# Edge scores of a graph layer: each tile with one node block, extra tiles, a ring of row tables, three bfloat16 parts

## What was changed

Each tile is now done once, with the block of nodes of its first edge. For each block of nodes one extra tile is added, the one in which the block begins; where the block begins with the tile's first edge the extra tile's numbers match no row. A new stage, `make_tables`, computes these lists on the chip: target minus block start for each edge, the block of each tile, and for each block its extra tile and the count at which its row table is free. The score loop runs over 98 blocks of 16 tiles in 9 units, the extra tile and then 8 pairs. Row tables lie in a ring of 8 and are loaded once each by SyncE; TensorE reads each tile's table number from a list. Node rows, edge features and their weights are split into three bfloat16 parts instead of two float32r parts, and the node pass shares the split between ScalarE and GpSimd. The store of gathered rows and the loads of a block are issued by ScalarE, and ScalarE copies source and target scores into two more columns of the product that VectorE sums. The gathered rows lie in the buffer `ex`.

The diff, cut to its core (of the score stage mostly the new lines):

```diff
-        hsp = f.sb("hsp", [P, 2, BL, 2, C + H], F32R)
+        hsp = f.sb("hsp", [P, 2, BL, 3, C + H], BF16)
+        rest = f.sb("rest", [P, 2, C + H])
...
-                dve.wait_ge(h_hi_s, m + 1)
-                nc.vector.tensor_tensor(hsp[:, u, b, 1, :], h[:, u, b, 0:C + H], hsp[:, u, b, 0, :].bitcast(F32),
-                                        ALU.subtract).then_inc(h_lo_s, 1)
...
+                    m, w = i * BL + b, (u * BL + b) % 2
+                    pool.wait_ge(h_hi_s, m + 1)
+                    pool.sem_inc(r.pool_hold, 1)
+                    if since(m, 2):
+                        pool.wait_ge(h_lo_s, m - 1)
+                        pool.sem_inc(r.pool_hold, 1)
+                    nc.gpsimd.tensor_tensor(rest[:, w, :], h[:, u, b, 0:C + H], hsp[:, u, b, 0, :],
+                                            ALU.subtract).then_inc(rest_s, 1)
+                    if since(m, 1):
+                        last_part(m - 1, 1 - w, u if b else 1 - u, (b - 1) % BL)
+                    if b == 3 and (not isinstance(i, int) or i < NB - 1):
...
+            def last_part(m, w, u, b):
+                pool.wait_ge(h_mid_s, m + 1)
+                pool.sem_inc(r.pool_hold, 1)
+                nc.gpsimd.tensor_tensor(hsp[:, u, b, 2, :], rest[:, w, :], hsp[:, u, b, 1, :],
+                                        ALU.subtract).then_inc(h_lo_s, 1)
...
+            def middle(m, w, u, b):
+                act.wait_ge(rest_s, m + 1)
+                nc.scalar.copy(hsp[:, u, b, 1, :], rest[:, w, :]).then_inc(h_mid_s, 1)
...
-                    pe.wait_ge(h_lo_s, m - 1)
+                    pe.wait_ge(h_s, m - 1)
...
+def make_tables(nc, t, r, ph):
...
+            sp.dma_start(t["d_loc"].rearrange("(w k n) -> w k n", w=NW, n=P), loc[:, :, :]).then_inc(laid, 16)
+            sp.dma_start(t["d_w0"].rearrange("(w k) -> w k", w=NW), w0[:, :]).then_inc(laid, 16)
...
+            sp.wait_ge(laid, 48)
+            sp.dma_start(ph.w0[:, :], t["d_w0"][None, :]).then_inc(laid, 16)
+            sp.dma_start(ph.num[:, :], t["d_num"][None, :]).then_inc(laid, 16)
...
+            link(V.tensor_scalar(w0[:, :], first[:, :], 7, None, ALU.arith_shift_right))
...
+            V.tensor_tensor(loc[:, :, :], drow[:, :, :], w0f[:, :, None].broadcast_to([NW, G, P]),
+                            ALU.subtract).then_inc(loc_s, 1)
...
+def edge_scores(nc, t, r, ph, al, spare):
...
+        hw = f.sb("hw", [P, RW, 3, CX], BF16)
+        hwx = f.sb("hwx", [P, 2, 3, CX], BF16)
+        dl = f.sb("dl", [P, 2, BW + P], I16)
+        ea = f.sb("ea", [9 * EF, 2, BW + P], BF16)
+        mt = f.sb("mt", [P, 2, W], BF16)
         rel = f.sb("rel", [P, 2, 2 * C])
...
+        pr = f.sb("pr", [P, 2, 2, H, D + 2])
+        red = f.sb("red", [P, 2, GP * H])
+        redx = f.sb("redx", [P, 2, H])
+        ew = f.sb("ew", [9 * EF, C], BF16)
         src = f.sb("src", [P, T], U32)
         sring = f.sb("sring", [P, 2, GP], U32)
...
+        hg = spare[:, 0:RB * GP * CX].rearrange("p (b k c) -> p b k c", b=RB, c=CX)
...
+            sp.dma_start(ew[:, :], t["d_ew"]).then_inc(w_in, 16)
+            for w in range(NW):
+                if w >= RW:
+                    done = sp.value_load(ph.num[0:1, 2 * w + 1:2 * w + 2], min_val=1, max_val=NBL * TL)
+                    sp.wait_ge(hd_s, done)
+                    sp.sem_inc(r.hold, 1)
+                sp.dma_start(hw[:, w % RW, :, :], t["d_hw"][w * P:(w + 1) * P, :].rearrange("p (a c) -> p a c", a=3)
+                             ).then_inc(hw_in, 16)
+                sp.wait_ge(hw_in, 16 * (w + 1))
+                sp.sem_inc(landed, 1)
...
+                    pool.wait_ge(as_s, i * (GP // 2) - (RB - 1) * (GP // 2))
                     pool.sem_inc(r.pool_hold, 1)
                 for j in range(GP):
...
+                    if j == GP // 2 and (not isinstance(i, int) or i < NBL - 1):
                         if since(i, 1):
...
+                            pool.wait_ge(gat[(u - 1) % RB], (turn * 2 + u // RB - (1 if k == 0 else 0)) * (16 * GP) + 16 * GP)
+                            pool.sem_inc(r.pool_hold, 1)
+                        indices(i + 1, (u + 1) % 2)
...
+            nc.vector.memset(al[:, :], 0.0).then_inc(add_s, 1)
+            def onehot(i, u, turn, j):
+                if j < 0:
+                    dve.wait_ge(dl_in[u % 2], LOADED * (turn * RB) + LOADED * (u // 2 + 1))
+                q = i * (BS + 1) + (j + 1)
+                if since(q, 2):
+                    dve.wait_ge(hd_s, i * TL + (-GT if j < 0 else 0 if j == 0 else 1 + (j - 1) * GT))
+                o = BW if j < 0 else j * W
+                n = P if j < 0 else W
+                nc.vector.tensor_scalar(mt[:, (u + j + 1) % 2, 0:n], dl[:, u % 2, o:o + n], r.jcol[:, 0:1], None,
+                                        ALU.is_equal).then_inc(mt_s, 1)
+            def multiply(i, n, m, v):
+                k = 2 if n else 1
+                dve.wait_ge(hd_s, tiles_done(i, n))
+                dve.wait_ge(rel_s, m + 1)
+                if since(m, 2):
+                    dve.wait_ge(red_s, m - 1)
+                nc.vector.tensor_tensor(pr[:, v, 0:k, :, 0:D],
+                                        rel[:, v, 0:k * C].rearrange("p (k h d) -> p k h d", k=k, d=D),
+                                        p_hd[:, v, 0:k, H:CX].rearrange("p k (h d) -> p k h d", d=D), ALU.mult).then_inc(pr_s, 1)
+            def reduce(n, m, v, u):
+                dve.wait_ge(pr_s, m + 1)
+                dve.wait_ge(ad_s, m + 1)
+                if n == 0:
+                    nc.vector.tensor_reduce(redx[:, u % 2, :], pr[:, v, 0, :, 0:D + 1], AX.X, ALU.add).then_inc(red_s, 1)
+                else:
+                    w = red[:, u % 2, (n - 1) * 2 * H:n * 2 * H]
+                    nc.vector.tensor_reduce(w, pr[:, v, :, :, :].rearrange("p k h d -> p (k h) d"), AX.X, ALU.add).then_inc(red_s, 1)
+            def add_extra(i, u):
+                e = dve.value_load(ph.num[0:1, bass.ds(i * 2, 1)], min_val=0, max_val=T - 1)
+                dve.wait_ge(red_s, i * UN + 1)
+                dve.wait_ge(add_s, i * 2 + 1)
                 dve.sem_inc(r.hold, 1)
...
+                sl = al[:, bass.ds(e * H, H)]
+                nc.vector.tensor_tensor(sl, sl, redx[:, u % 2, :], ALU.add).then_inc(add_s, 1)
+            def add_block(i, u):
+                dve.wait_ge(red_s, i * UN + UN)
+                dve.wait_ge(add_s, i * 2 + 2)
+                sl = al[:, bass.ds(i * (GP * H), GP * H)]
                 nc.vector.tensor_tensor(sl, sl, red[:, u % 2, :], ALU.add).then_inc(add_s, 1)
...
+            def body(i, u, turn):
+                for n, m, v in units(i, u):
+                    if n == 0:
+                        onehot(i, u, turn, 0)
+                    elif n % 2:
+                        j = (n + 1) // 2
+                        if j < BS:
+                            onehot(i, u, turn, j)
+                        elif not isinstance(i, int) or i + 1 < NBL:
+                            onehot(i + 1, (u + 1) % U, turn + (u + 1) // U, -1)
+                    multiply(i, n, m, v)
+                    if n == 0:
+                        if since(i, 1):
+                            reduce(UN - 1, m - 1, 1 - v, u - 1)
+                            add_block(i - 1, u - 1)
+                    else:
+                        if n == 1 and since(i, 1):
+                            dve.wait_ge(add_s, i * 2 + 1)
+                        reduce(n - 1, m - 1, 1 - v, u)
+                        if n == 2:
+                            add_extra(i, u)
+            onehot(0, 0, 0, -1)
...
+            def load(i, b):
+                nc.scalar.dma_start(dl[:, b, 0:BW], t["d_loc"][None, bass.ds(i * BW, BW)].broadcast_to([P, BW])).then_inc(dl_in[b], 16)
+                nc.scalar.dma_start(dl[:, b, BW:BW + P], t["d_xloc"][None, bass.ds(i * P, P)].broadcast_to([P, P])).then_inc(dl_in[b], 16)
+                nc.scalar.dma_start(ea[:, b, 0:BW], t["d_ea"][:, bass.ds(i * BW, BW)]).then_inc(dl_in[b], 16)
+                e = act.value_load(ph.num[0:1, bass.ds(i * 2, 1)], min_val=0, max_val=T - 1)
+                nc.scalar.dma_start(ea[:, b, BW:BW + P], t["d_ea"][:, bass.ds(e * P, P)]).then_inc(dl_in[b], 16)
+                nc.scalar.dma_start(hwx[:, b, :, :], rows(t["d_hw"], i).rearrange("p (a c) -> p a c", a=3)).then_inc(dl_in[b], 16)
+            def relu(n, m, v):
+                act.wait_ge(enc_s, m + 1)
+                if since(m, 2):
+                    act.wait_ge(pr_s, m - 1)
+                k = 2 if n else 1
+                nc.scalar.activation(rel[:, v, 0:k * C], p_enc[:, v, 0:k * C], ACT.Relu).then_inc(rel_s, 1)
+            def target(n, m, v):
                 act.wait_ge(pr_s, m + 1)
...
+                k = 2 if n else 1
+                nc.scalar.copy(pr[:, v, 0:k, :, D:D + 1].rearrange("p k h o -> p k (h o)"), p_hd[:, v, 0:k, 0:H]).then_inc(ad_s, 1)
+            def origin(n, m, v, k):
+                if since(m, 2):
```

(109 more changed lines are left out.)

210 lines of the change are left out of this document (108 added, 102 removed).

## What the kernel has to compute

```python
h = (x @ W.T).reshape(n, H, D)
src, dst = (edge_index[0], edge_index[1])
h_src = h[src]
h_dst = h[dst]
alpha = jnp.einsum('ehd,hd->eh', h_src, a_src) + jnp.einsum('ehd,hd->eh', h_dst, a_dst)
enc = jax.nn.relu(edge_attr @ edge_W.T + edge_b).reshape(-1, H, D)
alpha = alpha + jnp.sum(enc * h_dst, axis=-1)
alpha = jnp.where(alpha >= 0, alpha, 0.2 * alpha)
...
out = jax.ops.segment_sum(h_src * attn[..., None], dst, num_segments=n)
```

## Where the time went without the edit

| | |
|---|---|
| median of 3 runs | 5406.76 us (5406.24 to 5410.94) |
| the profiled execution, its own time | 5413.26 us |
| its span in the profile | 5412.0 us |
| TensorE busy (matmul / weight load) | 4493.0 us (83%) / 3443.4 us (64%) |
| VectorE busy | 3983.1 us (74%) |
| ScalarE busy | 1379.7 us (25%) |
| GpSimd busy | 2259.8 us (42%) |
| mean granted TensorE clock | 0.747 |
| moved by DMA | 1068.80 MB, mean 197 GB/s |

### Profiler output for the unedited kernel

How to read it: one execution, slowest core, us unless ns; L and a number is a source line. 1 busy time by engine, 2 the same in 40 slices (tenths; PEclk the granted TensorE clock), 3 DMA queues, 4 the chain that set the end, 5 groups by cost and what they waited for, 6 DMA issues and landing times. The chain is left out here.

```text
span 5412.0 us, 95402 instructions
## 1 busy us (share of the span) xinstructions
PE 4493.0 (83%) x17934; PEld 3443.4 (64%) x17934; DVE 3983.1 (74%) x8790; ACT 1379.7 (25%) x3891; POOL 2259.8 (42%) x2668
## 2 busy tenths in 40 slices
PE   4997995777888899999999804888888886699999
PEld 3665784556666666767776602566666665588888
DVE  4665894666677777778777768899999999644544
ACT  2332342222333333333333302000000001222222
POOL 1221785777777777777777040000000004312222
PEclk9998997555555555555555555999999996599999
DMA  5656453888898999999999411766665554311111
GB/s 191 218 196 228 148 159 115 284 286 299 291 300 300 305 307 305 311 306 314 311 311 301 113 28 54 208 202 201 185 183 173 167 160 135 120 35 39 37 37 37
DMA packets 460354, 1068.80 MB, mean 197 GB/s; under 512 B 62289, under 2 KB 256366, under 8 KB 447230
## 3 DMA queue, kind: packets, MB, share of 16 engines
q1 hardware_dynamic: 370910, 644.05, 38.8%
q0 software_dynamic: 89376, 423.99, 22.6%
HBM read 729.41 MB, written 338.40 MB: 197 GB/s over the span
## 5 line engine op out<-in xcount | busy, mean ns | idle before, releaser
L958 POOL DMA_INDIRECT score_hg<-d_h,score_sring x1568 | 1499.2, 956 | 463.8 <-issue 437.1
L1071 PE MATMUL score_p_hd<-score_hw,score_mt 128*128 128x264 f32 x3936 | 1228.6, 463 | 0.0
L1342 PE MATMUL sum_p_o<-sum_x,sum_mm 128*128 128x264 f32 x3936 | 998.2, 397 | 185.8 <-DVE sum_x L1312 146.8
L1071 PEld LDWEIGHTS score_p_hd<-score_hw,score_mt 128*128 128x128 f32 x3936 | 925.6, 320 | 222.5 <-issue 180.5
L1063 PE MATMUL score_p_enc<-score_ew,score_ea 12*128 12x256 f32 x1968 | 778.0, 494 | 295.9 <-DVE score_mt L974 262.1
L1342 PEld LDWEIGHTS sum_p_o<-sum_x,sum_mm 128*128 128x128 f32 x3936 | 709.2, 190 | 474.8 <-issue 377.9
L1063 PEld LDWEIGHTS score_p_enc<-score_ew,score_ea 12*128 12x128 f32 x1968 | 489.2, 307 | 538.8 <-issue 538.8
L1043 ACT ACTIVATE score_rel<-score_p_enc 128x512 f32<-128x512 f32 x984 | 587.7, 597 | 889.0 <-PE score_p_enc L1063 716.8
L1001 DVE TENSOR_TENSOR score_pr<-score_rel,score_p_hd 128x512 f32<-128x512 f32 x984 | 670.4, 681 | 27.4 <-PE score_p_hd L1071 12.7
L1016 DVE TENSOR_REDUCE score_red<-score_pr 128x16 f32<-128x512 f32 x984 | 625.8, 677 | 0.2 <-issue 0.2
L1451 POOL TENSOR_TENSOR acc_acc<-acc_acc,edge_ex 128x256 f32 (+1 forms) x98 | 78.6, 833 | 1310.2 <-DMA edge_ex<-d_x 1310.2
(11 more groups left out here) (215 smaller groups left out, 4710.4 us busy)
## 6 DMA issues: line engine op xcount, KB each, us to landing
d_g<-score_hg POOLq DMA_DIRECT2D x98, 2112.0 KB
sum_hg<-d_g SPq DMA_DIRECT2D x392, 528.0 KB, 3.7
score_hw<-d_hw SPq DMA_DIRECT2D x492, 264.0 KB
score_dstb<-in_dst_row SPq DMA_DIRECT2D x492, 128.0 KB
d_hw<-node_hsp SPq DMA_DIRECT2D x14, 1848.0 KB, 6.4
score_hg<-d_h,score_sring POOLq DMA_INDIRECT x1568
node_x<-in_x SPq DMA_DIRECT2D x16, 896.0 KB, 5.8
d_h<-node_h SPq DMA_DIRECT2D x14, 924.0 KB, 8.7
```

The source lines that it names most:

```text
L958: nc.gpsimd.indirect_dma_start(hg[:, k, j, :], None, t["d_h"][:, :], bass.IndirectOffsetOnAxis(sring[:, u % 2, j:j + 1], 0)).then_inc(gat[ ...
L1071: last = nc.tensor.matmul(p_hd[:, p, k, 0:CX], mt[:, u, e], hw[:, u, part, :], start=(part == 0), stop=(part == 1))
L1342: last = nc.tensor.matmul(p_o[:, u, 0:CX], mm[:, v, k, :], x[:, v, k, :], start=(k == 0), stop=(k == GT - 1))
```

## Forecast, written ahead of the run

GpSimd's gathers were taken to bound the score stage, about 20.1 us per block. The sum was 5407 - 88 - 80 + 35 + 15 + 50 = 5339; predicted 5335 us, range 5265 to 5480.

## Timing with the edit

The kernel now needs 11.1% more time.

| | before | after |
|---|---|---|
| median | 5406.5 us (4 runs) | 6002.91 us (4 runs, 6000.53 to 6012.44) |
| ratio after / before | | 1.1105 (95% interval 1.1086 to 1.1124) |
| span of the profiled execution | 5412.0 us | 6011.1 us |
| first instruction of the score stage on GpSimd | 910.00 us | 959.18 us |
| first load of the softmax stage | 3078.70 us | 3671.94 us |

Of the 599 us between the spans, 49 lie ahead of the score stage, 544 in it and 6 behind it. The page of the kernel after: busy time of the engines, then TensorE's busy share, the granted clock and the DMA share in 40 slices.

A forecast was written before the change was run, and what follows sets the result against it.

The forecast's parts named there:

- Gathers as the floor, 20.1 us per block: Score stage, GpSimd: the gathers stay and become the floor, about 20.1 us per block of 16 tiles.
- Row products of a pair, estimated at 1.3 to 1.4 us: Score stage, TensorE: six bfloat16 products take 1.3 to 1.4 us, so 8.5 pairs take 16 to 18 us per block.
- Store and copy off GpSimd, and the tail gone, 168 us: Score stage: moving gathered-row store and score copy off GpSimd saves 88 us; TensorE's tail after the last gather shrinks about 80.
- The table stage and the longer split, 50 us: Ahead of the first gather: table stage adds about 35 us; longer chain of splits at the start about 15 us.
- 0.5 us per block for register reads and for loads behind the store: Score stage: TensorE's per-tile register read and wait, plus loads queued behind ScalarE's 2.1 MB store, add 50 us in all.
- The strongest way to slower: register reads that add 0.5 us per tile, 5540 us: Score stage, TensorE: reads not overlapping products add 0.5 us per tile at half clock, about 5540 us; slower had chance 0.25.
- A loop of 23 us closed by store and loads in one ring: Score stage, ScalarE's ring: store and loads close a 23 us loop per block, about 5540 us; slower had chance 0.25.
- Room for GpSimd in the node pass: Node pass: it gives GpSimd work, but room was counted on there; no size was given.

## Looking back

### Why the prediction was wrong

The change was slower because TensorE's own instruction stream sets the pace of the score loop. For each tile it reads the table number into a register, waits on a semaphore against it, and takes the addresses of three products from it. In the trace this row of instructions takes 1.32 us per tile where nothing slows it, while the tile's three products take 0.66 us at half clock (six take 1.50 us, three 0.84), so it cannot hide behind them. With all of it taken out and the products left as they are, the kernel took 5314.3 us instead of 6002.91. With one read, wait and address per pair of tiles it took 5489.21 us. With the unused read alone it took 5505.07 us, with read and wait 5576.19, with read and address 5825.66. The Trainium skill says in "Perfetto Trace Analysis", section "Sequencer-only Instruction (DRAIN, etc)", that the sequencer takes up the next instruction only after such an instruction has waited, run and pushed its update. By that rule a row of them adds up, and these traces agree: each register instruction of a tile starts after the one before has ended, and gaps of about 0.4 to 0.5 us stand ahead of the second tile's products where its address hangs on the read and the read takes its usual 0.30 us.

- **Gathers as the floor, 20.1 us per block.** Nearly right as a floor: with the register work taken out, blocks took 20.6 us, against 21.0 before. It was not what paced this kernel, whose blocks took 27.4 us.
- **Row products of a pair, estimated at 1.3 to 1.4 us.** A little short: the group of six takes 1.50 us by the measure by which the four f32 products take 1.25. The conclusion drawn from it was right as far as products go: a pair takes 1.97 us with its feature products, so 8.5 pairs take 16.7 us per block, inside the 16 to 18 that were summed and under the gathers. What it left out is everything in TensorE's stream that is not a product.
- **Store and copy off GpSimd, and the tail gone, 168 us.** The mechanisms were there but gave nothing, as GpSimd came to wait for TensorE. Without the register work the score stage took 133 us less than before (2036.0 us against 2168.7), and the kernel came out 84 us under before, with the 50 us of new work ahead included.
- **The table stage and the longer split, 50 us.** Right: the score stage began 49.2 us later. The split put 13 us of that ahead of the node pass (51.4 us before, 64.6 after) and the table stage about 33 ahead of the first gather.
- **0.5 us per block for register reads and for loads behind the store.** This is the term that failed. Measured, the register work cost 689 us, or 7.0 us per block. The prediction let the read and the wait of each tile hide behind the products. It did not add up what the stream issues for one tile, the address of each product included, and set that sum (1.32 us) against the products of one tile (0.66 us).
- **The strongest way to slower: register reads that add 0.5 us per tile, 5540 us.** The right mechanism with a wrong size, and it was given as the less likely outcome. Even its own price was summed too low. 5540 us fits the other cause named with it, a loop of 23 us per block; for the reads, 16 tiles at 0.5 us are 8 us on top of 16 to 18, which is 24 to 26 us per block, and over 98 blocks 180 to 380 us more than the 2169 us that the stage took before, or 5640 to 5840 us with the 50 us ahead of it. The rest came from a larger hold per tile, and part of it from reads held up by the store: above the usual 0.30 us the reads add up to 202 us, and to 39 us with a quarter of the store's bytes, where the kernel took 5888.5 us.
- **A loop of 23 us closed by store and loads in one ring.** It did not bind: without register work, and with the same store and loads in the same ring, blocks took 20.6 us.
- **Room for GpSimd in the node pass.** Right: the pass took 470.0 us, against 469.2 before.

### What to carry to other kernels

Before putting a read of a register on the busiest engine, add up every instruction that its stream issues for one tile, those that work out the products' addresses included, and compare that time with the products of one tile, not with the whole block. Work out tile numbers once for a larger group, or choose them so that the address is known when the program is built; here one read per pair instead of one per tile took 514 us off. When an engine's busy share falls and its idle time is marked issue, look at what its stream carries between its products.

### What the runs showed of the hardware

- A register read on TensorE took 0.30 us (median of 1568) and held the stream for 0.75 us with the instructions around it. An unused one is nearly free while products are queued ahead of it: the group of six stays at 1.50 us. The Trainium skill gives TensorE a queue of 64 in "TensorE: Matmul & The Clock Gate" (table at the top); that the stream can run ahead of its products agrees with this trace.
- With an address taken from a register, an instruction of 46 ns stands ahead of each product's weight load. With read and address a tile holds the stream for 1.25 us and the tiles of a pair stand about as far apart, of which 0.66 us are products.
- A read on TensorE takes longer just after a large store is issued: 0.66, 0.92 and 1.19 us on average in the first, second and third 2 us after the issue of 2.1 MB, and 0.30 us from 10 us on. With the DMA engines busy at 1.00 tiles stood 1.77 to 1.92 us apart, and 1.32 to 1.35 us with a quarter of the store's bytes. A busy share of 0.81 did not slow the reads (0.30 us from 2218 to 2226 us).
- A bfloat16 weight load took 104 ns on average in the score stage of the kernel after, an f32 one 320 ns before, and three bfloat16 row products per tile took 0.72 us against 0.59 for two f32 ones (half of 1.43 and of 1.18 us, from the first product to the next feature products).
- The granted clock stayed at 0.5 (1.2 GHz) in the stage with TensorE busy for 68% of the time, as it had with 94% before. Without register work it was 0.60 on average over the same 400 us. What raised it was not looked into.
